# Scatter stage of a graph network kernel: VectorE's instructions cut into shorter pieces, one-hots moved, four tables in place of five

## The chip, the cores and the metric

The kernel runs on one core of one Trainium2 chip. A core has five engines with queues of their own: TensorE (PE in the profile), VectorE (DVE), ScalarE (ACT), GpSimd (POOL) and SyncE (SP). The metric is the time of one execution on the device, in microseconds (us).

## What is computed

Four layers over a graph of 3125 nodes with 64 features and 103125 directed edges, sorted by their end `dst`. The change lies in what layers 0 and 1 sum over the edges, by the edge's other end `src`:

```python
cdiff = jnp.abs(curvature[row] - curvature[col])[:, None]      # layer 0, row = src, col = dst
gate = jax.nn.sigmoid(cdiff * W_curv[:, 0] + b_curv)
msg = x[col] * gate
summed = jax.ops.segment_sum(msg, row, num_segments=N)
cnt = jax.ops.segment_sum(jnp.ones((msg.shape[0], 1), msg.dtype), row, num_segments=N)
...
sums = jax.ops.segment_sum(edge_attr, src, num_segments=n_nodes)   # layer 1
```

Both sums and the count go to the same node, so an edge is one row of 129 numbers (64 + 64 + 1) that is added to row `src` of a table. Layer 2 (five SAGE convolutions, max and mean over incoming edges) and layer 3 follow and are not touched.

## The kernel before

The stages run one after the other: prep, scatter (about 140 to 1618 us), nodes, the SAGE layers, the last layer. Each stage is one block in which every engine has a program of its own, written out in order; semaphores tie them together. There is no scheduler.

**Scatter.** The edges lie as 128 partitions x 810 columns. A column of 128 edges is a tile; 27 tiles (`TC`) are a chunk, and there are 30 chunks (`NCH`). One step of the loop handles one chunk, two steps are one round of the hardware loop. Sources are random, so a tile's 128 rows must be added to 128 places. That is done in two ways:

- The first 20 tiles of a chunk (`SENT`) go through GpSimd. A tile can name a node twice, which one accumulating DMA doesn't add up, so VectorE compares every pair of a tile (`compare`, L947, giving `same`), TensorE multiplies `same` with the rows (L1112) so that each row holds the sum of its node, ScalarE copies the result from PSUM (L845), and all but one of the equal rows are sent to a spare row (`count`, L957, and `index_rows`, L971 to L975). GpSimd then issues one indirect DMA for each tile (L1166), which adds 128 rows in DRAM. The DMAs go round `NT` = 5 tables; the next on the same table waits until the one before has landed.
- The last 7 tiles (`SUMMED`) go through TensorE: VectorE writes a one-hot of 3072 columns for each (`node_hot`, L893; two buffers, `HOTS`), and TensorE multiplies it with the rows' three bf16 parts, 18 matmuls of 512 columns (L1094). The 53 nodes beyond 3072 and the counts have small one-hots (`extra_hots`, L902 and L904); `leave_rest` (L919) and `low_part` (L926) subtract the upper parts.

The messages need the gate: `find` (L935, L940) and `curvature` (L965, L966) look up the source's curvature, `fill_lines` (L982, L985) carries the destination's row along, `gate_arguments` (L993 to L997) and ScalarE's sigmoid make the gate, `gated` (L1007) multiplies.

VectorE's order in a step for chunk i is: index rows of i, fill lines, one-hot 3 of chunk i-1, gate arguments, one-hot 4, find of i+1, one-hot 5, compare of i+1, one-hot 6, gated, extra one-hots, leave_rest, one-hot 0 of chunk i, low_part, the first half of count, one-hot 1, the second half, one-hot 2, add_extra, curvature of i+1.

The waits that matter: a one-hot waits until TensorE has freed its buffer. `index_rows` waits at L975 for `sent`, which GpSimd's queue raises (L1170) once all DMAs of the chunk two back have landed, and ScalarE's copies into `sums` wait for it too. GpSimd waits for the index rows, for each tile's sums and for the table. SyncE loads the next chunk's tiles as soon as `compare` has read the old ones.

**Nodes.** Table 0 and the `NT` others (one holds TensorE's sums) are loaded and added by VectorE (L1230).

A few lines of GpSimd's program, in which NT sets the distance of two DMAs on one table:

```python
pool.wait_ge(table_done[at % NT], g * (16 * 2 * SENT // NT) + 16 * (at // NT + 1))
pool.sem_inc(stepped, 1)
pool.indirect_dma_start(
    tables[at % NT], bass.IndirectOffsetOnAxis(ap=to_row[:, k, i:i + 1], axis=0),
    sums[:, k, i, :], None, compute_op=ALU.add).then_inc(table_done[at % NT], 16)
if i == NT - 1:
    pool.sem_inc(sent[1 - k], 1)
```

## Time and profile before

| | |
|---|---|
| median of 3 runs | 6617.23 us (6609.86 to 6621.86) |
| profiled execution | 6619.77 us, of which the span is 6618.0 |
| busy in the span | PE 5575.5 us, VectorE 5301.5, GpSimd 4612.0, ScalarE 2754.8 |
| window 600 to 1400 (scatter) | PE 655.1 of 800 us, VectorE 638.1, ScalarE 262.1, GpSimd 697.0 |
| TensorE's granted clock there | 0.89 of full speed |
| DMA engines there | 61% busy, 98 GB/s |

The profile is of one execution. A timeline row gives start, duration, engine, line, operation, output and inputs, and in brackets how long the engine had been idle and what released it. Rows of the same kind that follow one another are merged (x10). Rows that follow each other at once overlap by some 0.08 us in their durations. GpSimd's durations are rough; start-to-start times are not.

### The profile page before, as it was taken

Reading aid. Unit: us, or ns where it says so; the run is one execution under the profiler, and the core shown is the slowest. Engines: PE = TensorE matmul, PEld = TensorE weight load, DVE = VectorE, ACT = ScalarE, POOL = GpSimd, SP = SyncE. Lnnn points to the kernel's source line nnn. Section 1 sums busy time; section 2 is a strip of 40 time slices with the busy share of each in tenths; the row PEclk is TensorE's granted clock in tenths of the full one; section 3 lists DMA queues with packets and bytes.
Section 4 is the critical chain, followed back from the end, with each engine's and each line's share of the span. In section 5 each row is a group of like instructions: output and inputs, shape, how many; then the busy total and the mean of one; then the engine's idle time right before and its main releaser. Section 6 shows DMA issues by size and latency. Waiting matters only on the chain. (4 is left out here: it accounts for less than half of the span.)

```text
span 6618.0 us, 161892 instructions
## 1 busy us (share of the span) xinstructions
PE 5575.5 (84%) x61949; PEld 4101.6 (62%) x61949; DVE 5301.5 (80%) x10283; ACT 2754.8 (42%) x2244; POOL 4612.0 (70%) x3938
## 2 busy tenths in 40 slices
PE   1788887885599987999799997999889996699995
PEld 0444444443477776777677775777667775455554
DVE  3878787873599997999789996999889996666663
ACT  0333333331155553555445553555545553232331
POOL 3688888886177766777577775777667774477772
PEclk7888888887699997999899997999989997788886
DMA  8656565655033332333233332333323332122220
GB/s 299 112 93 104 93 102 94 103 94 89 25 116 118 123 108 81 118 114 125 91 92 124 116 122 70 114 125 116 111 80 116 123 118 74 39 79 75 76 79 24
DMA packets 401954, 673.50 MB, mean 102 GB/s; under 512 B 204837, under 2 KB 282960, under 8 KB 380805
## 3 DMA queue, kind: packets, MB, share of 16 engines
q0 software_dynamic: 194192, 165.76, 16.0%
q1 hardware_dynamic: 181246, 209.60, 12.2%
q10 hardware_dynamic: 26382, 296.81, 11.1%
q14 instruction: 107, 0.88, 0.0%
q8 instruction: 27, 0.44, 0.0%
HBM read 294.43 MB, written 377.45 MB: 102 GB/s over the span
## 5 line engine op out<-in xcount | busy, mean ns | idle before, releaser
L241 POOL DMA_INDIRECT sage_edges_got<-h_rows,all_index x2550 | 2600.4, 1020 | 1067.6 <-issue 1062.7
L299 PE MATMUL sage_edges_ps_feat<-sage_edges_hots,all_parts 125*64 125x320 bf16 x45000 | 3121.5, 300 | 184.4 <-DVE sage_edges_hots L263 174.9
L299 PEld LDWEIGHTS sage_edges_ps_feat<-sage_edges_hots,all_parts 125*64 125x64 bf16 x45000 | 2565.5, 110 | 722.3 <-DVE sage_edges_hots L263 261.0
L263 DVE TENSOR_SCALAR sage_edges_hots<-all_picked_src,all_node_id 125x1280 bf16<-125x1280 f16 x3750 | 1881.2, 565 | 115.4 <-PE sage_edges_ps_feat L299 56.7
L1166 POOL DMA_INDIRECT table<-scatter_sums,scatter_to_row x600 | 1228.6, 2048 | 249.9 <-issue 126.8
L1094 PE MATMUL scatter_ps_node<-scatter_sum_hots,scatter_row_parts 128*128 128x512 bf16 x3780 | 1006.2, 404 | 180.3 <-DVE scatter_sum_hots L893 179.8
L1377 ACT ACTIVATE sage_edges_both<-sage_run_max 128x1728 f32<-128x1728 f32 x150 | 497.2, 3315 | 714.6 <-DVE sage_run_max L1409 710.3
L241 POOL DMA_INDIRECT last_edges_got<-h_rows,all_index x570 | 568.0, 996 | 324.5 <-issue 298.2
L1094 PEld LDWEIGHTS scatter_ps_node<-scatter_sum_hots,scatter_row_parts 128*128 128x128 bf16 x3780 | 381.3, 103 | 532.4 <-DVE scatter_sum_hots L893 203.5
L1380 ACT ACTIVATE sage_edges_both<-sage_run_sum 128x1728 f32<-128x1728 f32 x150 | 496.5, 3310 | 504.7 <-DVE sage_run_sum L1409 504.7
L275 PE MATMUL last_edges_ps_feat<-last_edges_hots,all_parts 125*64 125x512 bf16 x4500 | 565.2, 416 | 27.2 <-DVE last_edges_hots L263 27.1
L1409 DVE TENSOR_TENSOR_SCAN sage_run_sum<-sage_edges_mask_sum,sage_edges_ps_work 128x1792 f32<-128x1792 bf16 x150 | 582.9, 3886 | 5.1
L1409 DVE TENSOR_TENSOR_SCAN sage_run_max<-sage_edges_mask_max,sage_edges_ps_work 128x1792 f32<-128x1792 bf16 x150 | 582.9, 3886 | 5.2
L263 DVE TENSOR_SCALAR last_edges_hots<-all_picked_src,all_node_id 125x1024 bf16<-125x1024 f16 x750 | 341.4, 491 | 171.6 <-PE last_edges_ps_feat L275 164.0
L275 PEld LDWEIGHTS last_edges_ps_feat<-last_edges_hots,all_parts 125*64 125x64 bf16 x4500 | 269.2, 120 | 302.7 <-issue 67.2
L845 ACT ACTIVATE scatter_sums<-scatter_ps_mixed 128x129 f32<-128x129 f32 x600 | 167.0, 278 | 618.4 <-PE scatter_ps_mixed L1112 618.4
L1371 ACT ACTIVATE sage_edges_ps_work<-sage_edges_got 128x1088 f32<-128x1088 f32 x150 | 315.6, 2104 | 141.2 <-DMA sage_edges_got<-h_rows,all_index 141.2
L1112 PEld LDWEIGHTS scatter_ps_mixed<-scatter_rows,scatter_same 128*128 128x128 f32 x1200 | 252.3, 211 | 108.9 <-ACT scatter_sums L845 15.0
L1364 ACT ACTIVATE sage_edges_mask_max<-all_keep_big 128x1792 bf16 (+1 forms) x150 | 254.6, 1698 | 109.2 <-ACT sage_edges_both L1380 109.2
L893 DVE TENSOR_SCALAR scatter_sum_hots<-scatter_col_id,all_src_c 128x3072 bf16<-128x3072 f16 x210 | 222.6, 1061 | 78.8 <-PE scatter_ps_node L1094 72.1
L1366 ACT ACTIVATE sage_edges_mask_sum<-all_keep 128x1792 bf16 (+1 forms) x150 | 252.2, 1682 | 0.0
L1112 PE MATMUL scatter_ps_mixed<-scatter_rows,scatter_same 128*128 128x129 f32 x1200 | 250.9, 293 | 0.0
(353 smaller groups left out, 4485.3 us busy)
## 6 DMA issues: line engine op xcount, KB each, us to landing
scan_rows<-sage_edges_both ACTq DMA_DIRECT2D x150, 1728.0 KB
all_picked_src<-by_tile SPq DMA_DIRECT2D x180, 320.0 KB
sage_edges_got<-h_rows,all_index POOLq DMA_INDIRECT x2550
first_rows<-prep_zero SPq DMA_DIRECT2D x30, 877.5 KB
scatter_filled<-first_rows SPq DMA_DIRECT2D x30, 877.5 KB, 15.8
scatter_rows<-in_edge SPq DMA_DIRECT2D x30, 864.0 KB, 6.3
sum_rows<-last_edges_both ACTq DMA_DIRECT2D x30, 864.0 KB
scatter_tile_hi<-hi_by_tile SPq DMA_DIRECT2D x30, 843.8 KB
```

What stands on the lines that cost most here:

```text
L241: pool.indirect_dma_start(got[:, k, i, :], None, rows, bass.IndirectOffsetOnAxis(ap=index[:, k, i:i + 1], axis=0)).then_inc(self.gathered[ ...
L263: nc.vector.tensor_scalar(hots[:, (k * NA + a) % RING, :], tile_src[0:NB, k, PICKED - self.xt:PICKED, :].rearrange("b t e -> b (t e)"), no ...
L275: ins = nc.tensor.matmul(ps_feat[side * D:(side + 1) * D, 0:SIDE_LAST * P], parts[:, a, s, :], hots[:, (k * NA + a) % RING, at:at + SIDE_L ...
L299: return nc.tensor.matmul(ps_feat[side * D:(side + 1) * D, q, 0:SPAN], parts[:, a, s, :], hots[:, (k * NA + a) % RING, at:at + SPAN], star ...
L1094: ins = nc.tensor.matmul(ps_node[:, p, :], row_parts[:, k, i, s, :], sum_hots[:, (k * SUMMED + i) % HOTS, p * 512:(p + 1) * 512], start=Fa ...
L1112: nc.tensor.matmul(ps_mixed[:, j % 2, BESIDE:BESIDE + RW], same[:, k, j, :], rows[:, k, j, :], start=True, stop=True).then_inc(summed, 1)
L1166: pool.indirect_dma_start(tables[at % NT], bass.IndirectOffsetOnAxis(ap=to_row[:, k, i:i + 1], axis=0), sums[:, k, i, :], None, compute_op ...
L1364: nc.scalar.activation(mm3, bc(keep_big[:, bass.ds(i, 1), :], [P, D, W1]), ACT.Copy).then_inc(masks, 1)
L1371: nc.scalar.activation(in3[:, :, 1:1 + source_rows.tp], got[:, k, :, :].rearrange("p t f -> p f t"), ACT.Copy).then_inc(source_rows.used[k ...
L1377: nc.scalar.activation(both[:, :, 0:D].rearrange("p t f -> p f t"), max3[:, :, 1:W1], ACT.Copy).then_inc(rows_ready, 1)
L1380: nc.scalar.activation(both[:, :, D:2 * D].rearrange("p t f -> p f t"), sum3[:, :, 1:W1], ACT.Copy).then_inc(rows_ready, 1)
L1409: v.tensor_tensor_scan(out[:], mask[:], turned, 0.0, keeps, joins).then_inc(scanned, 1)
```

## The change

Six edits, all in the scatter stage, and one constant that the nodes stage shares:

- `node_hot` writes its 3072 columns as two instructions of 1536.
- `extra_hots`: L902 works on 6 tiles and 1 tile (318 and 53 columns) in place of 7; L904 on 3, 3 and 1 (375, 375, 125 columns).
- `leave_rest` and `low_part`: pieces of 2, 2, 2 and 1 tiles in place of 3, 3 and 1.
- `find` (its second part, L940) and `curvature` (both parts): three pieces of 9 tiles.
- The order in a step: one-hot 3 stands ahead of the index rows, 4 behind fill_lines, 5 behind gate_arguments, 6 behind find. `before_hot(7)` and `before_hot(8)` write nothing, since there are 7 one-hots (0 to 6); so none stands between compare and gated. compare is called in two halves that follow each other directly.
- `NT` is 4: four tables for GpSimd and one for TensorE's sums. `sent` is raised at i = 3 in place of 4.

```diff
...
-NT = 5
+NT = 4
...
+SHORT = 3
+PAIR = 2
...
                     def node_hot(c, k, i):
...
-                        v.tensor_scalar(sum_hots[:, (k * SUMMED + i) % HOTS, :], col_id[:, 0:FULL * 512],
-                                        src_c[:, bass.ds(c * TC + (SENT + i), 1)], None,
-                                        ALU.is_equal).then_inc(sum_hot_made, 1)
+                        for n0, n in pieces(FULL * 512, FULL * 256):
+                            ins = v.tensor_scalar(sum_hots[:, (k * SUMMED + i) % HOTS, n0:n0 + n], col_id[:, n0:n0 + n],
+                                                  src_c[:, bass.ds(c * TC + (SENT + i), 1)], None, ALU.is_equal)
+                        ins.then_inc(sum_hot_made, 1)
...
                     def extra_hots(c, first):
...
-                        at = bass.ds(c * TC + SENT, SUMMED)
-                        v.tensor_tensor(rest_hot[:], bc(col_id[:, FULL * 512:N].unsqueeze(1), [P, SUMMED, REST]),
-                                        bc(src_c[:, at].unsqueeze(2), [P, SUMMED, REST]), ALU.is_equal).then_inc(extra_made, 1)
-                        v.tensor_tensor(hot_hi[:], bc(count_h[:].unsqueeze(1), [P, SUMMED, NB]),
-                                        bc(src_hi[:, at].unsqueeze(2), [P, SUMMED, NB]), ALU.is_equal).then_inc(extra_made, 1)
+                        for t0, n in pieces(SUMMED, 2 * SHORT):
+                            at = bass.ds(c * TC + (SENT + t0), n)
+                            ins = v.tensor_tensor(rest_hot[:, t0:t0 + n, :],
+                                                  bc(col_id[:, FULL * 512:N].unsqueeze(1), [P, n, REST]),
+                                                  bc(src_c[:, at].unsqueeze(2), [P, n, REST]), ALU.is_equal)
+                        ins.then_inc(extra_made, 1)
+                        for t0, n in pieces(SUMMED, SHORT):
+                            at = bass.ds(c * TC + (SENT + t0), n)
+                            ins = v.tensor_tensor(hot_hi[:, t0:t0 + n, :], bc(count_h[:].unsqueeze(1), [P, n, NB]),
+                                                  bc(src_hi[:, at].unsqueeze(2), [P, n, NB]), ALU.is_equal)
+                        ins.then_inc(extra_made, 1)
...
                     def add_extra(c):
...
                     def leave_rest(c, k):
...
-                        for t0, n in pieces(SUMMED, GR):
+                        for t0, n in pieces(SUMMED, PAIR):
...
                     def low_part(c, k):
...
-                        for t0, n in pieces(SUMMED, GR):
+                        for t0, n in pieces(SUMMED, PAIR):
...
-                        link(v.tensor_tensor(hot_lo[:, k, :, :], bc(count_h[:, 0:NA].unsqueeze(1), [P, TC, NA]),
-                                             bc(src_lo[:, bass.ds(c * TC, TC)].unsqueeze(2), [P, TC, NA]), ALU.is_equal))
-
-                    def compare(c, k):
-
-                        dve.wait_ge(same_free, c + 1)
-                        for i in range(SENT):
+                        for t0, n in pieces(TC, PIECE):
+                            ins = v.tensor_tensor(hot_lo[:, k, t0:t0 + n, :], bc(count_h[:, 0:NA].unsqueeze(1), [P, n, NA]),
+                                                  bc(src_lo[:, bass.ds(c * TC + t0, n)].unsqueeze(2), [P, n, NA]),
+                                                  ALU.is_equal)
+                        link(ins)
+
+                    def compare(c, k, i0, i1):
+
+                        if i0 == 0:
+                            dve.wait_ge(same_free, c + 1)
+                        for i in range(i0, i1):
...
-                        ins.then_inc(same_made, 1)
+                        if i1 == SENT:
+                            ins.then_inc(same_made, 1)
...
                     def count(c, k, i0, i1):
...
                     def curvature(c, k, link):
...
-                        link(v.tensor_tensor(picked[:], picked[:], hot_lo[:, k, :, :], ALU.mult))
-                        v.tensor_reduce(curv_src[:, k, :], picked[:], AX, ALU.add).then_inc(pick_used, 1)
+                        for t0, n in pieces(TC, PIECE):
+                            ins = v.tensor_tensor(picked[:, t0:t0 + n, :], picked[:, t0:t0 + n, :],
+                                                  hot_lo[:, k, t0:t0 + n, :], ALU.mult)
+                        link(ins)
+                        for t0, n in pieces(TC, PIECE):
+                            ins = v.tensor_reduce(curv_src[:, k, t0:t0 + n], picked[:, t0:t0 + n, :], AX, ALU.add)
+                        ins.then_inc(pick_used, 1)
...
                     def index_rows(c, k, q, link):
...
                     def step(i, k, q, link, first=False, last=False):
+                        def before_hot(j):
+                            if not first and j < SUMMED:
+                                node_hot(i - 1, 1 - k, j)
+
+                        before_hot(3)
...
-                        if not first:
-                            node_hot(i - 1, 1 - k, 3)
+                        before_hot(4)
...
-                        if not first:
-                            node_hot(i - 1, 1 - k, 4)
+                        before_hot(5)
...
-                        if not first:
-                            node_hot(i - 1, 1 - k, 5)
+                        before_hot(6)
...
-                            compare(i + 1, 1 - k)
-                        if not first:
-                            node_hot(i - 1, 1 - k, 6)
+                            compare(i + 1, 1 - k, 0, SENT // 2)
+                        before_hot(7)
+                        if not last:
+                            compare(i + 1, 1 - k, SENT // 2, SENT)
+                        before_hot(8)
...
-                    compare(0, 0)
+                    compare(0, 0, 0, SENT)
...
```

VectorE's program at the start of a step in the loop, before (the curvature ends, the loop begins, the index rows are made up to L975):

```order
L966 TENSOR_REDUCE scatter_curv_src<-scatter_picked 128x27
L1050 UNCONDITIONAL_BRANCH
L971 TENSOR_SCALAR scatter_dup<-scatter_dup 128x20
L87 ISA
L972 ISA
L972 SCALAR_TENSOR_TENSOR scatter_diff<-all_src_f,scatter_spare,scatter_dup 128x20
L87 REGISTER_ALU
L974 REGISTER_ALU
L975 TENSOR_TENSOR scatter_to_row<-all_src_f,scatter_diff 128x20
```

and now (L984 is the old L966, L990 to L994 the old L971 to L975, L896 the one-hots):

```order
L984 TENSOR_REDUCE scatter_curv_src<-scatter_picked 128x9 x3
L1073 UNCONDITIONAL_BRANCH
L1073 ISA
L896 ISA
L896 TENSOR_SCALAR scatter_sum_hots<-scatter_col_id,all_src_c 128x1536 x2
L990 TENSOR_SCALAR scatter_dup<-scatter_dup 128x20
L89 ISA
L991 ISA
L991 SCALAR_TENSOR_TENSOR scatter_diff<-all_src_f,scatter_spare,scatter_dup 128x20
L89 REGISTER_ALU
L993 REGISTER_ALU
L994 TENSOR_TENSOR scatter_to_row<-all_src_f,scatter_diff 128x20
```

The one-hot 3 of the chunk before moved from behind the scans to ahead of the index rows, in two halves.

VectorE's program from the end of compare to the extra one-hots, before (`same` is compare's output, `rows` the gated products', `rest_hot` and `hot_hi` the extra one-hots):

```order
L947 TENSOR_SCALAR scatter_same<-scatter_tile_src,all_src_c 128x128
L892 REGISTER_ALU
L893 ISA
L893 TENSOR_SCALAR scatter_sum_hots<-scatter_col_id,all_src_c 128x3072
L1007 TENSOR_TENSOR scatter_rows<-scatter_gate,scatter_fill_out 128x3x64 x2
L1007 TENSOR_TENSOR scatter_rows<-scatter_gate,scatter_fill_out 128x64
L1007 TENSOR_TENSOR scatter_rows<-scatter_gate,scatter_fill_out 128x3x64 x6
L1007 TENSOR_TENSOR scatter_rows<-scatter_gate,scatter_fill_out 128x2x64
L902 ISA
L902 TENSOR_TENSOR scatter_rest_hot<-scatter_col_id,all_src_c 128x371
L904 ISA
L904 TENSOR_TENSOR scatter_hot_hi<-all_count_h,all_src_hi 128x875
```

and now (L960 is the old L947, L1026 the old L1007, L906 and L912 the old L902 and L904):

```order
L960 TENSOR_SCALAR scatter_same<-scatter_tile_src,all_src_c 128x128
L1026 TENSOR_TENSOR scatter_rows<-scatter_gate,scatter_fill_out 128x3x64 x2
L1026 TENSOR_TENSOR scatter_rows<-scatter_gate,scatter_fill_out 128x64
L1026 TENSOR_TENSOR scatter_rows<-scatter_gate,scatter_fill_out 128x3x64 x6
L1026 TENSOR_TENSOR scatter_rows<-scatter_gate,scatter_fill_out 128x2x64
L906 ISA
L906 TENSOR_TENSOR scatter_rest_hot<-scatter_col_id,all_src_c 128x318
L906 ISA
L906 TENSOR_TENSOR scatter_rest_hot<-scatter_col_id,all_src_c 128x53
L912 ISA
L912 TENSOR_TENSOR scatter_hot_hi<-all_count_h,all_src_hi 128x375
```

The one-hot between them is gone, the products are as they were, and what follows them comes in more pieces.

## Rows read from the trace of the kernel before

**Rows 1.** Page, groups: line engine op out<-in count | busy, mean ns | idle before.

```profile
L1166 POOL DMA_INDIRECT table<-scatter_sums,scatter_to_row x600 | 1228.6, 2048 | 249.9 <-issue 126.8
```

**Rows 2.** List of line L1166: durations in ns; times from issue to landing.

```profile
L1166 POOL DMA_INDIRECT table<-scatter_sums,scatter_to_row x600: 1544/1654/9667, 200.7 to 1610.2; - x150
...
DMA to landing us min/median/max: 3.2/3.4/15.1
```

**Rows 3.** Timeline of GpSimd: start, us, instruction [idle before]; first and last long one.

```profile
227.34 8.70 POOL L1166 DMA_INDIRECT table<-scatter_sums,scatter_to_row  x1 [0.30 <-issue]
...
1502.29 8.70 POOL L1166 DMA_INDIRECT table<-scatter_sums,scatter_to_row  x1 [0.30 <-issue]
```

**Rows 4.** Timeline of 838.5 to 850, GpSimd and VectorE.

```profile
839.67 1.01 DVE L893 TENSOR_SCALAR scatter_sum_hots<-scatter_col_id,all_src_c 128x3072 bf16<-128x3072 f16 x1
839.87 8.70 POOL L1166 DMA_INDIRECT table<-scatter_sums,scatter_to_row  x1 [0.30 <-issue]
...
840.60 3.95 DVE L1007 TENSOR_TENSOR scatter_rows<-scatter_gate,scatter_fill_out 128x192 f32<-128x192 f32 x10
...
844.47 0.53 DVE L902 TENSOR_TENSOR scatter_rest_hot<-scatter_col_id,all_src_c 128x371 bf16<-128x371 f16 x1
...
844.93 1.06 DVE L904 TENSOR_TENSOR scatter_hot_hi<-all_count_h,all_src_hi 128x875 bf16<-128x875 bf16 x1
845.91 1.21 DVE L919 TENSOR_TENSOR scatter_rows<-scatter_rows,scatter_row_parts 128x384 f32<-128x384 f32 x3
...
847.04 1.01 DVE L893 TENSOR_SCALAR scatter_sum_hots<-scatter_col_id,all_src_c 128x3072 bf16<-128x3072 f16 x1
```

**Rows 5.** Timeline of the last step, 1545 to 1560, the same engines.

```profile
1547.37 4.00 DVE L1007 TENSOR_TENSOR scatter_rows<-scatter_gate,scatter_fill_out 128x192 f32<-128x192 f32 x10
...
1549.19 7.11 POOL L1166 DMA_INDIRECT table<-scatter_sums,scatter_to_row  x1 [0.30 <-issue]
```

**Rows 6.** Timeline of two places with a one-hot before find.

```profile
878.90 1.00 DVE L893 TENSOR_SCALAR scatter_sum_hots<-scatter_col_id,all_src_c 128x3072 bf16<-128x3072 f16 x1
...
879.01 4.38 POOL L1166 DMA_INDIRECT table<-scatter_sums,scatter_to_row  x1 [0.30 <-issue]
...
927.65 1.01 DVE L893 TENSOR_SCALAR scatter_sum_hots<-scatter_col_id,all_src_c 128x3072 bf16<-128x3072 f16 x1
...
928.16 1.92 POOL L1166 DMA_INDIRECT table<-scatter_sums,scatter_to_row  x1 [0.30 <-issue]
928.58 1.36 DVE L935 TENSOR_SCALAR scatter_turned_hot<-scatter_tile_hi,all_lane 125x1152 bf16<-125x1152 f16 x3
...
929.87 0.85 DVE L940 TENSOR_TENSOR scatter_hot_lo<-all_count_h,all_src_lo 128x675 bf16<-128x675 bf16 x1
```

**Rows 7.** Waits in 600 to 1400: us in total, times, longest us.

```profile
DVE scatter_to_row L975 <- POOLq L1170: 95.4, 17, 8.7
...
DVE scatter_sum_hots L893 <- PE scatter_ps_node L1094: 29.6, 17, 3.2
DVE scatter_dup L971 <- issue: 26.1, 8, 3.5
```

**Rows 8.** Timeline of VectorE at 244 to 247, and of ScalarE at 810.

```profile
244.24 1.02 DVE L893 TENSOR_SCALAR scatter_sum_hots<-scatter_col_id,all_src_c 128x3072 bf16<-128x3072 f16 x1 [1.89 <-PE scatter_ps_node L1094]
...
247.17 0.18 DVE L971 TENSOR_SCALAR scatter_dup<-scatter_dup 128x20 f32<-128x20 f32 x1
...
810.58 0.28 ACT L845 ACTIVATE scatter_sums<-scatter_ps_mixed 128x129 f32<-128x129 f32 x1 [0.59 <-PE scatter_ps_mixed L1112]
```

**Rows 9.** Timeline of the next stage, 2003 to 2006, VectorE and GpSimd.

```profile
2003.92 2.60 DVE L263 TENSOR_SCALAR sage_edges_hots<-all_picked_src,all_node_id 125x1280 bf16<-125x1280 f16 x5
2004.58 1.11 POOL L241 DMA_INDIRECT sage_edges_got<-h_rows,all_index  x1 [0.30 <-issue]
```

**Rows 10.** Timeline of VectorE in the nodes stage, additions of the tables.

```profile
1653.17 7.07 DVE L1230 TENSOR_TENSOR nodes_acc<-nodes_acc,nodes_part 125x3225 f32<-125x3225 f32 x2 [62.94 <-DMA nodes_part<-table]
1660.41 10.63 DVE L1230 TENSOR_TENSOR nodes_acc<-nodes_acc,nodes_part 125x3225 f32<-125x3225 f32 x3 [0.17 <-DMA nodes_part<-table]
```

## The prediction, made before the change was timed

> **What bounds the kernel now.** I read the page first, then the scatter stage by itself, since the diff touches nothing that runs later except the number of tables. The page's costliest lines put GpSimd's L1166 there [rows 1]: 600 indirect DMAs that add rows into the tables, 2048 ns each on average, 249.9 us idle before them. The list of one line [rows 2] says that the shortest takes 1544 ns and half of them under 1654, so the mean is carried by a few long ones, up to 9667 ns. In the timeline there is always 0.30 us between one and the next. These are 599 x 0.30 = 180 of the 249.9 us idle, and the other 70 lie ahead of the first. So from the first at 200.7 to the end of the last at 1611.8, 1411 us in all, GpSimd never waits for work: it is the bound of the stage. A step is one chunk of 27 tiles, 20 of them sent through GpSimd: its floor is 20 x (1.55 + 0.305) = 37.1 us. What is over it is 600 x (2.048 - 1.55) = 298 us, 9.9 us for each of the 30 steps.
>
> Where does the excess lie? Following GpSimd in time, 28 of the 600 instructions take 8.7 to 9.7 us, one in each steady step, the first at 227.34 and the last at 1502.29 [rows 3]. They hold 28 x 7.3 = 204 us of the 298. With four of 3 to 7 us it is 217 us, and 82 us (2.7 us a step) are spread over the rest as 0.1 to 0.9 us each.
>
> What do the long ones wait for? [rows 4] shows one with VectorE beside it. It begins at 839.87, 0.20 us after a one-hot of 3072 columns (L893) had begun, and ends at 848.57. In between VectorE runs without a gap: the gating products L1007, L902, L904, L919, another one-hot, and after it the first gap, at 848.05. SyncE's large loads begin at the same moment, so they could be the cause; the last step tells them apart. There SyncE has no next chunk to load, and the wait is there again, 7.11 us, beginning inside L1007 and ending after the same run of instructions [rows 5]. So it is VectorE's unbroken run that holds GpSimd, not the loads.
>
> A one-hot alone does less: at 928.16 GpSimd's instruction begins 0.51 us after a one-hot and takes 1.92 us, though three 1152-column instructions follow with no gap; at 879.01 it begins 0.11 us after one and takes 4.38 us, until the gap behind L940 [rows 6]. GpSimd is let in at the end of an instruction of VectorE if it came late in it, and misses it if it came early in a long one, and then waits for a gap or for a change of kind. I see the pattern in the counts: of the instructions that began 0.3 to 0.7 us after a one-hot all took under 2.2 us; of those that began 0.1 to 0.2 us after one and had a long successor behind it, all 31 took over 3.
>
> VectorE itself is not short of time. In the window 600 to 1400 it waits 95.4 us in 17 steps at L975 for GpSimd's queue (the row list of a chunk may be rewritten only when the chunk two back has landed) and 29.6 us for TensorE to free a one-hot buffer [rows 7]. All of that follows GpSimd's pace: a step is 800 / 17 = 47.1 us, of which 95.4 / 17 = 5.6 are VectorE's wait at L975. **VectorE's own step is thus 47.1 - 5.6 = 41.5 us**, the next bound. (Every second step has 26.1 / 8 = 3.3 us in it at the loop's end, before L971.)
>
> **The change, part by part.**
>
> Cost of the pieces on VectorE. Start to start, a 3072-column one-hot takes 0.93 us (839.67 to 840.60 [rows 4]) and a 1152-column one 1.29 / 3 = 0.43 (928.58 to 929.87 [rows 6]): 0.13 us fixed. Two halves of 1536 take 1.06. Seven one-hots a step: +0.9 us. For two-input instructions 875 columns take 0.98 and 371 take 0.46 [rows 4]: 0.07 us fixed. The split of L902 adds one piece, L904 two, the subtractions one each, L940, L965 and L966 two each, 11 x 0.07 = +0.8 us. Together **+1.7 us a step on VectorE**, 50 us in the stage. It hides under the 5.6 us wait at L975 as long as GpSimd's step stays above 43.2 us; if that cover goes, it counts in full.
>
> The one-hots' places. One-hot 3 now stands ahead of the index rows, that is ahead of the wait for GpSimd's queue, 4 behind the scans, 5 behind the gate arguments, 6 behind find; none stands between the comparison and the gating products any more. Ahead of L975 it must wait for TensorE to finish one-hot 1. Between the sums, which come 0.59 + 0.28 = 0.87 us apart, TensorE needs 6 x 0.87 us for a one-hot, and frees number 1 about 5.2 us after number 0; VectorE, let into one-hot 2 at 244.24, is at L971 at 247.17, 2.9 us later, 3.4 with the added pieces [rows 8]. So 1.8 us of wait appears in front of L971, hidden in every second step by the 3.3 us at the loop's end: +0.9 us a step on average if VectorE is the bound, nothing if GpSimd is. Bounds 0 and 1.8. Who is queued behind it: L975 and through it GpSimd's list, which is used over 30 us later, so nobody is late. TensorE waits less for one-hots, but is not the bound. VectorE's step becomes 41.5 + 1.7 + 0.9 = **44.1 us** (43.2 to 45.0).
>
> The long wait of GpSimd. The one-hot in front of the gating products was what GpSimd's instruction missed in 28 steps; it is gone, and so is the 1 us length. Pieces of about this kind and length run in the next stage: five of 1280 columns in 2.60 us, back to back, and GpSimd's gathers beside them take 1.11 us against 0.94 [rows 9]; in 1900 to 3000 us over 300 gathers met such runs and none took over 1.33. So I take it that a halved one-hot is never missed. What is left is a request that falls into L1007 itself, whose 10 pieces are unchanged. For this I have one instruction, the 7.11 us one: it missed. Against it, all that fell into L926's pieces (24, 1.73 us each) or into the scans (over 50, at most 2.1) were let in at the next boundary. If it is let in, the stage's long wait is 0 to 1 us; if it misses, it waits until the run breaks, which the short ends (53, 125 and 128 columns) may bring forward from 7.0 us behind L1007's start to 4.3. The value I take is 2 us a step in place of 7.3, between the ends 0.5 and 7. The 2.7 us of small waits: the one-hots' share (about half) shrinks with their length, the extra pieces add boundaries: 2.5 us, bounds 2 and 3.5.
>
> Four tables. A table's DMA must have landed before the table's next one, now four intervals later instead of five, 4 x 1.86 = 7.4 us. Half of them land within 3.4 us of their start, the latest in 15.1 [rows 2]. That one can only be an 8.7 us one with SyncE's loads in flight, 15.1 - 8.7 = 6.4 behind its end; a short one there would land after 1.55 + 6.4 = 8.0 us, 0.6 too late. I take 0.5 us a step, bounds 0 and 1. In the stage behind, the five additions of 3.5 us (7.07 + 10.63 us [rows 10]) become four: -3.5 us, and up to -3.5 more if the first begins earlier because there is one table less to load. Together -5 us (-3.5 to -7).
>
> GpSimd's step is then 37.1 + 2 + 2.5 + 0.5 = 42.1 us, below VectorE's 44.1. **VectorE becomes the bound**, 47.1 - 44.1 = 3.0 us a step less, over 28 steps 84 us; GpSimd, no longer a whole chunk behind at the end, gives some 5 us more. 84 + 5 + 5 = 94; I take off 4 for steps in which a long wait still strikes: 90. The profiled execution took 6619.8 us (span 6618.0, 1.8 around it), so it would take 6530; it is 2.5 us above the median of 6617.2, so the forecast is **6528 us**. Its own range, from 43.2 to 45.0 a step, is 6500 to 6556.
>
> One rule speaks against my reading. The row shows waits of 7 us through some 16 instructions of VectorE, most with two inputs [rows 4, 5]. The Trainium skill, "SBUF — State Buffer", section "Who interferes with whom", says that whoever starts first holds the shared port pair for its whole instruction and the other is blocked until that one ends, and that a two-input tensor_tensor hinders only a GpSimd instruction that reads SBUF. By that rule GpSimd would be let in at the end of the first one-hot, its step today would be 37.1 + 2.7 = 39.8 us, and VectorE's 41.5 would already be the bound. The trace agrees for the short waits and not for the long ones; the sum goes by the rows.
>
> **The rivals.**
>
> A, half of it: the request falls into L1007 and misses in most steps. Then GpSimd stays the bound, and the wait runs from a random point in the first 1.86 us of L1007 to the second one-hot 7.0 us on: 6.0 us instead of 7.3. With 0.2 less in small waits and 0.5 more for the tables that is 1.0 us a step, 30 us, or 2.7 us more a step, 111 us, which VectorE's 44.1 caps at 84, if the 53-column piece ends it at 4.3. Between them, 45 us and 5 for the tables: 6567. For it: the 7.11 us row. Against it: L926 and the scans.
>
> B, nothing moves: the phase in which GpSimd arrives is set by its own queue through L975, and it settles where one wait of 7 us remains in each step; only the one-hots' small waits shrink, and the tables' 0.5 eats that. 5 us from the tables, nothing else: 6612, between 6600 and 6625. This is also the case of the change not doing what it says.
>
> C, slower: the long wait stays and a second one comes in the same step. The place is one-hot 5, which now stands directly in front of find: what GpSimd misses there costs 4.38 - 1.55 = 2.8 us [rows 6], and is seen in two steps of 30 today. With it in each step and 1 us for the tables, 3.8 x 28 = 106, less 5: up to 6718, and half of it, 6665, if it strikes every second step. It decides from the point at which a step's waits sum to more than 9.9 us. For it: GpSimd and VectorE are locked in phase, so that what happens once happens in every step. Against it: the halved one-hots.
>
> **How the numbers follow.** My forecast 0.50, A 0.21, B 0.12, C 0.13, and 0.04 for a gain beyond the forecast's range (VectorE's extra pieces cheaper than 0.07 us). A measurement of this kernel can tell about 0.2%, 13 us, from no change. Faster: 0.50 + 0.21 + 0.04 + a quarter of B = 0.78; same: the rest of B = 0.09; slower 0.13. The range reaches from 6500 through A to B's upper end, 6625, and leaves out C and the 0.04. The likeliest case and its range are given above.
>
> **What would show it.** Right: no instruction of L1166 over 5 us in most steps, its mean near 1.70 us instead of 2.05 and, as it is then not the bound, idle times over 0.30 before it with ScalarE's sums as releaser; VectorE's wait at the index rows near 0; a step of about 44 us. The long wait alone is read from L1166's longest. A would show instructions of 6 to 7.5 us beginning inside the gating products, B the same 8.7 us ones, C two long ones a step. Four tables: waits of L1166 for its own DMAs, and four additions of 3.52 us. Wrong would be above all the step from "late requests are let in" to L1007: it rests on two other kinds of instruction.

## The result, and the profile after

| | before | after |
|---|---|---|
| median | 6617.5 us (7 runs, 6609.9 to 6622.6) | 6645.3 us (7 runs, 6633.8 to 6663.7) |
| span of the profiled execution | 6618.0 us | 6652.3 us |

The ratio is 1.0045, 95% interval 1.0033 to 1.0056: the change costs 28 us. The forecast was 6528 us, the range 6500 to 6625. The lines that answer to [rows 1] and [rows 2]; on the page, and in the list of the one line (L1189 is the old L1166):

```profile
L1189 POOL DMA_INDIRECT table<-scatter_sums,scatter_to_row x600 | 1213.4, 2022 | 297.7 <-issue 132.2
```

```profile
L1189 POOL DMA_INDIRECT table<-scatter_sums,scatter_to_row x600: 1543/1570/10411, 199.9 to 1642.1; - x150
its engine sat idle before it (us, times) until:
  issue: 132.2, 414
  ACT scatter_sums L847: 129.0, 112
  DMA table<-scatter_sums,scatter_to_row: 36.4, 74
...
DMA to landing us min/median/max: 3.2/3.4/15.5
```

The median fell from 1654 to 1570 ns, so the small waits have shrunk as meant; the mean is still 2022, so long ones remain; and the idle time before the line rose from 249.9 to 297.7 us. The last DMA starts at 1642.1 in place of 1610.2: all but a few us of the loss lies in the scatter stage. The timeline of after, first GpSimd alone near the start, then VectorE and GpSimd in a steady step, then VectorE in the nodes stage (start, us, engine, line, instruction; answers to [rows 3, 4, 6, 10]):

```profile
231.06 8.04 POOL L1189 DMA_INDIRECT table<-scatter_sums,scatter_to_row  x1 [0.31 <-issue]
...
984.16 4.89 POOL L1189 DMA_INDIRECT table<-scatter_sums,scatter_to_row  x1 [0.30 <-issue]
984.24 1.14 DVE L896 TENSOR_SCALAR scatter_sum_hots<-scatter_col_id,all_src_c 128x1536 bf16<-128x1536 f16 x2
...
985.30 1.36 DVE L944 TENSOR_SCALAR scatter_turned_hot<-scatter_tile_hi,all_lane 125x1152 bf16<-125x1152 f16 x3
...
986.59 0.99 DVE L950 TENSOR_TENSOR scatter_hot_lo<-all_count_h,all_src_lo 128x225 bf16<-128x225 bf16 x3
987.81 1.15 DVE L896 TENSOR_SCALAR scatter_sum_hots<-scatter_col_id,all_src_c 128x1536 bf16<-128x1536 f16 x2 [0.24 <-DVE scatter_hot_lo L950]
...
993.14 3.96 DVE L1026 TENSOR_TENSOR scatter_rows<-scatter_gate,scatter_fill_out 128x192 f32<-128x192 f32 x10
993.15 8.23 POOL L1189 DMA_INDIRECT table<-scatter_sums,scatter_to_row  x1 [0.30 <-DMA table<-scatter_sums,scatter_to_row]
...
997.54 1.20 DVE L912 TENSOR_TENSOR scatter_hot_hi<-all_count_h,all_src_hi 128x375 bf16<-128x375 bf16 x3
998.66 1.29 DVE L928 TENSOR_TENSOR scatter_rows<-scatter_rows,scatter_row_parts 128x256 f32<-128x256 f32 x4
...
999.87 1.37 DVE L896 TENSOR_SCALAR scatter_sum_hots<-scatter_col_id,all_src_c 128x1536 bf16<-128x1536 f16 x2
...
1001.16 1.28 DVE L935 TENSOR_TENSOR scatter_row_parts<-scatter_rows,scatter_row_parts 128x256 bf16<-128x256 f32 x4
...
1684.83 14.19 DVE L1253 TENSOR_TENSOR nodes_acc<-nodes_acc,nodes_part 125x3225 f32<-125x3225 f32 x4 [67.99 <-DMA nodes_part<-table]
```

Two waits stand in one step where there was one. The first starts 0.08 us ahead of one-hot 5, which now stands directly in front of find, and lasts 4.89 us. Less the 1.55 us that an undisturbed one takes, it is let in at 987.50, where L950 ends and VectorE has a gap of 0.24 us. The second starts at 993.15 with the first product and is let in at 993.15 + 8.23 - 1.55 = 999.83, after ten products, two L906, three L912 and four L928, as the next one-hot starts: the run of [rows 4], in more pieces and with no one-hot in front. Reckoned in the same way the wait of [rows 4] ended at 847.02, also as the one-hot behind the subtraction starts, and not at the gap at 848.05 that the prediction named. So do 24 of the 28 long waits of before. The other four (9.63 to 9.67 us) sat out that one-hot too and ended in the gap behind it. The waits on the engines in 600 to 1400 us (us in total, times, longest), for [rows 7]:

```profile
DVE scatter_to_row L994 <- POOLq L1193: 57.7, 14, 8.1
...
DVE scatter_sum_hots L896 <- PE scatter_ps_node L1117: 51.7, 24, 3.2
POOL table L1189 <- ACT scatter_sums L847: 36.7, 59, 2.7
POOL table L1189 <- DMA table<-scatter_sums,scatter_to_row: 16.2, 36, 2.4
```

VectorE still waits for GpSimd's queue, so GpSimd still sets the pace. **The account of GpSimd** from its first start to its last end, with each of the 600 durations less 1.55 as its wait and each idle time over 0.305 as idle: before 1411 us = floor 1113 + waits over 3 us 217 + small waits 82 + idle 0; after 1444 = 1113 + 248 + 35 + 48. Long waits +31, small waits -46, idle +48: +33 us. The nodes stage gives back 4: the additions end 59.2 us after GpSimd's last DMA before (1671.0 - 1611.8) and 55.4 after (1699.0 - 1643.6). Of the 34 us between the two spans this leaves 6, further on, that I did not follow up.

### The profile page after: what moved, and what is told of

Read it like the earlier page. It is cut to its first block and busy times, and to the rows that moved or that the text cites. A ratio compares the mean times of both kernels' runs of the same rounds, so it can differ in the third digit from the quotient of the medians.

```text
span 6652.3 us, 162568 instructions
## 1 busy us (share of the span) xinstructions
PE 5580.9 (84%) x61949; PEld 4108.7 (62%) x61949; DVE 5356.0 (81%) x10822; ACT 2754.3 (41%) x2244; POOL 4603.9 (69%) x3937
## 5 line engine op out<-in xcount | busy, mean ns | idle before, releaser
L1189 POOL DMA_INDIRECT table<-scatter_sums,scatter_to_row x600 | 1213.4, 2022 | 297.7 <-issue 132.2
L896 DVE TENSOR_SCALAR scatter_sum_hots<-scatter_col_id,all_src_c 128x1536 bf16<-128x1536 f16 x420 | 254.3, 647 | 165.5 <-PE scatter_ps_node L1117 117.5
L1135 PEld LDWEIGHTS scatter_ps_mixed<-scatter_rows,scatter_same 128*128 128x128 f32 x1200 | 236.6, 197 | 94.0 <-issue 7.5
L1495 POOL DMA_INDIRECT sage_agg<-scan_rows,all_end_row x125 | 133.3, 1066 | 160.7 <-POOLq L1365 124.1
```

The source lines that it names most:

```text
L896: ins = v.tensor_scalar(sum_hots[:, (k * SUMMED + i) % HOTS, n0:n0 + n], col_id[:, n0:n0 + n], src_c[:, bass.ds(c * TC + (SENT + i), 1)], ...
L1189: pool.indirect_dma_start(tables[at % NT], bass.IndirectOffsetOnAxis(ap=to_row[:, k, i:i + 1], axis=0), sums[:, k, i, :], None, compute_op ...
```

## The experiments

All in one table. "Waits over 3 us" counts L1166's instructions (by whichever line number) longer than 3 us, with the sum of what is over 1.55; "small" is the same sum of the others; "idle" is as above; "step" is the mean distance of VectorE's index rows in the loop. All four are from the profiled execution of each kernel. The ratio is of the mean times, against runs of before made beside them (their medians were 6618.3, 6620.1 and 6619.0 us), so it differs a little from the quotient of two medians in this table; differences between two experiments are good to some 15 to 25 us.

| kernel | median us | ratio to before (95%) | waits over 3 us | small | idle | step |
|---|---|---|---|---|---|---|
| before | 6617.5 | 1 | 32: 217 | 82 | 0 | 47.2 |
| after | 6645.3 | 1.0045 (1.0033, 1.0056) | 48: 248 | 35 | 48 | 48.2 |
| e2 pieces, old places, 5 tables | 6661.4 | 1.0061 (1.0039, 1.0084) | 53: 302 | 33 | 0 | 48.7 |
| e7 the same, one-hots whole | 6636.6 | 1.0027 (1.0015, 1.0039) | 30: 222 | 88 | 0 | 47.7 |
| e5 new places only | 6613.9 | 0.9988 (0.9977, 0.9999) | 30: 190 | 100 | 0 | 46.9 |
| e3 four tables only | 6630.0 | 1.0016 (1.0005, 1.0027) | 31: 212 | 83 | 17 | 47.7 |
| e1 after, five tables | 6576.0 | 0.9951 (0.9918, 0.9985) | 35: 197 | 41 | 10 | 45.5 |
| e10 products read in order | 6557.5 | 0.9906 (0.9890, 0.9923) | 30: 166 | 78 | 0 | 45.5 |
| e4 before, two gaps | 6539.2 | 0.9873 (0.9853, 0.9893) | 41: 83 | 113 | 31 | 44.8 |
| e6 after, five tables, two gaps | 6575.6 | 0.9933 (0.9915, 0.9952) | 9: 30 | 84 | 131 | 45.7 |
| e9 after, two gaps | 6570.0 | 0.9931 (0.9913, 0.9949) | 6: 20 | 81 | 153 | 46.0 |
| e8 before, gaps at 3 places | 6534.8 | 0.9867 (0.9847, 0.9887) | 0 | 110 | 98 | 44.3 |
| e11 before, four gaps | 6520.4 | 0.9856 (0.9834, 0.9877) | 18: 31 | 95 | 66 | 43.6 |
| e12 the same, longer pieces | 6518.0 | 0.9848 (0.9829, 0.9868) | 24: 38 | 131 | 29 | 43.8 |

### The pieces: e2 and e7

e2 is after with `NT = 5` and the one-hots where they were (against after, part):

```diff
-                        before_hot(3)
                         index_rows(i, k, q, link)
                         fill_lines(i, link)
-                        before_hot(4)
+                        old_hot(3)
...
-NT = 4
+NT = 5
```

> The short pieces alone: five tables, and one-hots 3 to 6 where they stood before (6 between the comparison and the gating products, 5 behind find). If the new places made the second long wait (4.8 us, seen in 23 steps of the changed kernel), it goes: one wait of about 8 us a step stays, 28 of them 195 us instead of 248, and the small waits stay at the changed kernel's 35 us instead of 82. GpSimd's excess is then 240 us, 59 below the kernel before: about 6560 us. If the second wait belongs to the pieces and not to the places, it is seen here too, and the time is that of the run with five tables.

Its timeline, VectorE and GpSimd, a steady step:

```profile
942.30 4.88 POOL L1185 DMA_INDIRECT table<-scatter_sums,scatter_to_row  x1 [0.30 <-issue]
942.38 1.14 DVE L896 TENSOR_SCALAR scatter_sum_hots<-scatter_col_id,all_src_c 128x1536 bf16<-128x1536 f16 x2
...
951.09 1.14 DVE L896 TENSOR_SCALAR scatter_sum_hots<-scatter_col_id,all_src_c 128x1536 bf16<-128x1536 f16 x2
951.29 9.08 POOL L1185 DMA_INDIRECT table<-scatter_sums,scatter_to_row  x1 [0.30 <-DMA table<-scatter_sums,scatter_to_row]
952.14 3.96 DVE L1026 TENSOR_TENSOR scatter_rows<-scatter_gate,scatter_fill_out 128x192 f32<-128x192 f32 x10
```

44 us slower than before. The request at 951.29 came 0.20 us into the first of two halves of a one-hot and was missed, as it was at a whole one. This refutes the sentence "a halved one-hot is never missed". And a second wait, of 4.88 us, stands in 24 of the 30 steps, at a place where the order is the old one: the halved one-hot in front of find. e7 takes only the halving back:

```diff
-                        for n0, n in pieces(FULL * 512, FULL * 256):
-                            ins = v.tensor_scalar(sum_hots[:, (k * SUMMED + i) % HOTS, n0:n0 + n], col_id[:, n0:n0 + n],
-                                                  src_c[:, bass.ds(c * TC + (SENT + i), 1)], None, ALU.is_equal)
-                        ins.then_inc(sum_hot_made, 1)
+                        v.tensor_scalar(sum_hots[:, (k * SUMMED + i) % HOTS, :], col_id[:, 0:FULL * 512],
+                                        src_c[:, bass.ds(c * TC + (SENT + i), 1)], None,
+                                        ALU.is_equal).then_inc(sum_hot_made, 1)
```

> The run with the pieces alone (6661 us, 24 waits of 4.9 us and 27 of 9 to 10) with the one-hots whole again. If the halved one-hots bring the second wait (GpSimd's instruction begins 0.08 us ahead of the first half in all 24), it goes, the long wait of 8.7 stays and the time is about 6610 us. If any shift of phase brings it, waits of about 4.4 us stay in 20 or more steps: 6645 to 6665 us.

6636.6: in this kernel the halving costs 25 us by the medians and 22 by the ratios, give or take 17; GpSimd's account has 24. With whole one-hots only one second wait (4.5 us) is left, and 29 of 8.7 to 9.9 us. The halving does shrink the small waits, from 88 to 33 us, which the forecast had reckoned at a few; the 24 second waits, 24 x 3.3 = 79 us, cost more. The other pieces cost the remaining 19 us (e7 against before). GpSimd's account has 11 of them: 5 of long waits, since the run that it sits out is longer, 8.96 us in place of 8.70, and 6 of small ones. The rest was not followed up.

It is not the length of the halves that brings the second wait, but where the request falls. In e2 it starts 0.08 us ahead of this one-hot in 24 of 28 steps, in e7 0.51 us into it in 26 of 28, where it takes 1.92 us as in [rows 6]. A whole one-hot is missed in the same way when the request comes 0.08 us ahead of it: e4, below, has five such, all of 4.57 us. The timeline of one of them, VectorE and GpSimd:

```profile
304.97 4.57 POOL L1167 DMA_INDIRECT table<-scatter_sums,scatter_to_row  x1 [0.30 <-ACT scatter_sums L845]
305.05 1.01 DVE L893 TENSOR_SCALAR scatter_sum_hots<-scatter_col_id,all_src_c 128x3072 bf16<-128x3072 f16 x1
305.98 1.36 DVE L935 TENSOR_SCALAR scatter_turned_hot<-scatter_tile_hi,all_lane 125x1152 bf16<-125x1152 f16 x3
```

So the halving shifted the engines against one another until the request fell there.

### The places: e5

Against before, the first and the last of the moves:

```diff
+                        before_hot(3)
                         index_rows(i, k, q, link)
...
-                        if not first:
-                            node_hot(i - 1, 1 - k, 6)
+                        before_hot(7)
```

> The kernel before with the one-hots' new places and nothing else (whole instructions, five tables). If the edits add up, the places are worth what separates the run with all but four tables from the run with the pieces alone, 6576 - 6661 = -85 us: 6533 us. If they don't, because the long wait in the products' run stays whatever stands in front of it and VectorE's step grows by the wait for TensorE ahead of the index rows, then one wait of about 8 us a step remains and the time is 6590 to 6620 us.

The places alone are worth 8 us by the ratio (the interval: 1 to 15) and 4 to 6 by the medians, at the edge of what can be told from nothing. 24 steps have a wait of 7.8 us and four of 8.7: without the one-hot in front the same wait begins 0.9 us later in the same run and ends at the same place. So the one-hot was not the cause of the wait, only the part of the run that stood first.

### The tables: e3 and e1

e3 is before with four tables, e1 is after with five:

```diff
-NT = 5
+NT = 4
```

```diff
-NT = 4
+NT = 5
```

> The kernel before with four tables and nothing else. If the number of tables costs what the changed kernel's trace shows behind its long waits (about 1.5 us for each), then + 28 x 1.5 = 42 us, - 5 us in the nodes stage: about 6655 us, and idle times over 0.30 us stand right behind each wait of 8.7 us. If they came from the changed phase, the time is 6612 us.

> The changed kernel with five tables again. Theory 1, the tables: behind every long wait GpSimd now idles 1 to 3 us more, 47.5 us in all, because a DMA on one of four tables has not landed; with five these idle times fall back to 0.30 us each, and the nodes stage takes 4 to 7 us more. About 6645 - 48 + 5 = 6602 us. Theory 2, the places of the one-hots alone: the idle time only takes up slack, GpSimd and VectorE lock again, and the time stays between 6635 and 6655 us.

In the old order the fourth table costs 12 us: GpSimd has 17 us of new idle time and 4 us less of waits; in the new one 69 us (after against e1; 62 by the ratios, give or take 23). In the new order the waits over 3 us fall with the fifth table from 48 to 35 (those of 4.4 to 4.9 us from 19 to 6) and the idle time from 48 to 10 us. In e1 VectorE's waits at the index rows are gone from the window's list, and it is the bound, at 45.5 us a step: e6, below, takes away most of GpSimd's long waits and the time stays where it is (6575.6 against 6576.0). The six runs of e1 spread from 6568 to 6632 us, far wider than those of any other kernel here; the trace is of one at 6577, and what made the slower ones slower is not shown. Since the time of one step is no longer the one that GpSimd's queue dictates, the two engines drift against one another and the second wait strikes in every fifth step only. I take the drift to be the reason; that the one follows from the other was not tried by itself.

### What ends the long wait: e10 and e4

Two readings were left of why the products are never interrupted: that their second input is read with a stride, or that the run has no gap. e10 reads the same number of elements in order:

```diff
+                    by_tile3 = fill_out[:, 0:TC * D].rearrange("p (t f) -> p t f", f=D)
...
-                                                      out3[:, 0:D, 1 + t0:1 + t0 + n].rearrange("p f t -> p t f"), ALU.mult)
+                                                      by_tile3[:, t0:t0 + n, :], ALU.mult)
```

> The kernel before, with the gating products reading their second input in the order in which it lies in memory. This leaves out the transposing view, so the products are of the wrong numbers; all else is the same. If the strided input is what lets no request in between the products, GpSimd is let in at the next boundary as in the subtractions (1.73 us), the long wait shrinks to below 5 us and the time to about 6530 us. If any unbroken run of two-input instructions does it, the wait stays at 8.7 us, or 8 us if the products get shorter, and the time at 6600 to 6620 us.

The ten products take about 1.5 us less in all, the wait is 7.29 us in 28 steps in place of 8.70: shorter by the shorter run and still to its end. The stride is not the cause. (Its 1% is not to be had, since other numbers are multiplied.)

e4 is before with one line, a wait of VectorE on its own last result after each of the two groups of products, that is behind the third and behind the tenth:

```diff
                             ins.then_inc(done, 1)
+                            dve.wait_ge(done, c + 1)
```

> The kernel before with two short waits of VectorE for its own results, one behind the first three pieces of the gating products and one behind the last. Theory: the long wait lasts until VectorE's unbroken run has a gap, whatever GpSimd's instruction does. It then ends about 1.8 us behind its start and takes 3.3 us in place of 8.7; a second one may be caught in the other seven pieces, up to 3 us. 3 to 4 us a step less, until VectorE's own 41.5 + 0.4 us bound: 6510 to 6540 us, and no instruction of L1166 over 6 us. Rival, the wait is not ended by gaps but by the kind of instruction that follows (a one-hot): 8.7 us as before, and 6620 to 6630 us.

```profile
989.93 1.01 DVE L893 TENSOR_SCALAR scatter_sum_hots<-scatter_col_id,all_src_c 128x3072 bf16<-128x3072 f16 x1
990.13 3.27 POOL L1167 DMA_INDIRECT table<-scatter_sums,scatter_to_row  x1 [0.30 <-issue]
990.86 4.12 DVE L1007 TENSOR_TENSOR scatter_rows<-scatter_gate,scatter_fill_out 128x192 f32<-128x192 f32 x10
...
993.71 1.55 POOL L1167 DMA_INDIRECT table<-scatter_sums,scatter_to_row  x1 [0.30 <-issue]
995.12 0.55 DVE L902 TENSOR_TENSOR scatter_rest_hot<-scatter_col_id,all_src_c 128x371 bf16<-128x371 f16 x1
```

That is the timeline of e4, VectorE and GpSimd. The request comes 0.20 us into the one-hot, as at 839.87 in [rows 4], and is through after 3.27 us in place of 8.70, let in at 990.13 + 3.27 - 1.55 = 991.85, as the third product ends. VectorE has the same instructions in the same order. Taken singly, the fourth product starts 0.30 us behind the third where it was 0.18, with 0.03 us between the end of the one and the start of the other: this is all that the gap is. The kernel is 1.3% faster, 78 us. So a gap ends the wait, though no kind and no length of instruction was changed. The one-hot ahead of find says the same: requests that come 0.12 us into it take 4.37 to 4.38 us in before and e4 (seven) and, with a gap behind this one-hot, 2.31 to 2.32 us in e8, e11 and e12 (eight). One of e11, below, beside VectorE, whose next instruction starts 1.16 us behind the one-hot in place of 0.93:

```profile
654.73 1.01 DVE L893 TENSOR_SCALAR scatter_sum_hots<-scatter_col_id,all_src_c 128x3072 bf16<-128x3072 f16 x1
654.85 2.32 POOL L1170 DMA_INDIRECT table<-scatter_sums,scatter_to_row  x1 [0.30 <-issue]
655.89 1.53 DVE L935 TENSOR_SCALAR scatter_turned_hot<-scatter_tile_hi,all_lane 125x1152 bf16<-125x1152 f16 x3
```

That GpSimd is let in at gaps alone does not follow: 24 of the 28 long waits of before end as the one at 847.02 does, without one.

### After with the gaps: e6 and e9

e9 is after with the same one line; e6 has `NT = 5` besides.

```diff
+                            dve.wait_ge(done, c + 1)
```

> The changed kernel with five tables and with the two gaps in the gating products. In the run with five tables alone VectorE no longer waits for GpSimd's queue (0.12 us ahead of the index rows) and its step is 45.6 us. Theory: VectorE is then the bound, so the gaps shorten GpSimd's long waits from 8 to about 3 us and gain little, 6560 to 6576 us, with GpSimd idle for the difference. Rival: GpSimd is still the bound in most steps, and 28 x 4 us go: about 6480 us.

> The changed kernel, four tables included, with the two gaps in the gating products. Between four and five tables it was 6645 against 6576 us without gaps, with 47.5 us of idle time behind long waits and 23 second waits. Theory: four tables cost only where a long wait delays the landing and holds GpSimd the bound; with waits of 3 us they cost nothing, and the time is that of the five-table run with gaps or 4 to 7 us less by the nodes stage: 6565 to 6580 us. Rival: four tables hold GpSimd back by themselves (a DMA lands too late while SyncE's loads are in flight): 6600 us or more.

The waits on the engines in e9, 600 to 1400 us:

```profile
POOL table L1190 <- ACT scatter_sums L847: 104.1, 76, 8.6
...
DVE scatter_sum_hots L896 <- PE scatter_ps_node L1118: 68.4, 27, 3.2
...
POOL table L1190 <- DMA table<-scatter_sums,scatter_to_row: 21.8, 63, 1.5
```

The changed kernel with two gaps takes 6570, 75 us less than without. GpSimd now waits up to 8.6 us for the first sums of a chunk (120 of its 153 us of idle time stand ahead of a chunk's first DMA), and no row of VectorE's wait for GpSimd's queue is in the list: VectorE is the bound, as the prediction had it. And four tables are no dearer than five (6570.0 against 6575.6, about the 4 us of the nodes stage). But the place of the one-hots and the pieces lose here: e4, without either, is at 6539.

### A better version: e8, e11 and e12

e8 adds to e4 a gap behind the seventh of the ten products and one behind every one-hot. e11 keeps the three gaps of the products and has one more behind a single one-hot, number 4, ahead of find. e12 is e11 with longer pieces: products of 7, 10 and 10 tiles, subtractions whole. Some lines of e11 against before, and the last two of e12 against e11 (`link` raises a semaphore at the instruction that it is given and lets VectorE wait for it):

```diff
+                            dve.wait_ge(sum_hot_made, (i - 1) * SUMMED + 5)
...
+                                if t0 == 3 * GR:
+                                    link(ins)
...
-                        for t0, n in pieces(SUMMED, GR):
+                        for t0, n in pieces(SUMMED, SUMMED):
```

> The kernel before with gaps in more places: the two of the run with 6539 us, one more inside the last seven gating products, and one behind every one-hot. If unbroken runs are the cause of all waits over 3 us, those of 4.4 us ahead of find (11 there) go too, and none is over 3.5 us. The gaps cost VectorE about 0.1 us each, 0.8 us a step. GpSimd's step then falls below 43 us; VectorE's own 41.5 + 0.8 and TensorE's waits are near it, so the time is 6510 to 6535 us. If VectorE is already the bound with two gaps: 6539 + 24 = 6563 us.

> The kernel before with four gaps: behind the first three gating products, behind the seventh, behind the last, and behind one-hot 4, ahead of find. No wait over 3.5 us, as with a gap behind every one-hot, but VectorE's step 0.5 us shorter: about 6522 us. If the seven gaps behind one-hots cost nothing: 6535 us.

> The run with four gaps, with longer instructions between them: gating products of 7, 10 and 10 tiles in place of ten pieces, and both subtractions whole. If gaps matter and lengths don't, GpSimd's waits rise only as far as the distance between gaps, none over 3.5 us, and VectorE saves 11 pieces of about 0.05 us: 6505 to 6525 us. If lengths matter, GpSimd's waits grow by up to 1 us at each long piece and the time is 6540 us or more.

The list of GpSimd's line in e8, and of e12:

```profile
L1170 POOL DMA_INDIRECT table<-scatter_sums,scatter_to_row x600: 1544/1614/2709, 201.0 to 1520.0; - x150
```

```profile
L1171 POOL DMA_INDIRECT table<-scatter_sums,scatter_to_row x600: 1545/1655/3161, 199.3 to 1508.5; - x150
```

In e8 no wait over 3 us is left, VectorE never waits for GpSimd's queue, and its own step, 44.3 us with a gap after each one-hot, is the bound. Fewer gaps give e11, 43.6 us a step and 6520.4. e12 takes 6518.0, the same within its interval and the fastest time of this study, 1.5% under before: with the gaps there, pieces of 7 to 10 tiles are as good as pieces of 3, and its longest wait is 3.16 us.

## Why the prediction was wrong, step by step

- **GpSimd's waits bound the stage, and VectorE's unbroken run makes them**: right. e4 and e10 bear it out. The Trainium skill, "SBUF — State Buffer", section "Who interferes with whom", says that in VectorE's 2-port modes, which use a port pair shared with GpSimd, whoever issues first holds the pair for its whole instruction. Taken over to this case, GpSimd would be let in when one instruction of VectorE ends. The short waits agree (1.92 us for a request 0.51 us into a one-hot), the long ones don't: in after it sat through the 19 instructions from 993.14 on, all of them tensor_tensor. Here the measurement decides.
- **"A halved one-hot is never missed"**: wrong, and the step on which the sign turned. Halved ones were missed in front of the products and ahead of find, 24 times (e2; 25 us against e7), as whole ones are when the request falls at the same point (e4). What decides is that point, which the halving shifted, and not the length. The sentence rested on the gathers of another stage beside a run of five instructions of one kind [rows 9]; there GpSimd fetches rows, here it adds them, and no run of that stage was compared with one as long as this.
- **The long wait falls from 7.3 to 2 us a step**, with its step "late requests are let in" carried over to L1007: wrong. All waits over 3 us come to 248 / 30 = 8.3 us a step in after; the long one alone is 8.04 - 1.55 = 6.5 where it strikes in full (25 steps). Requests that met the first products sat the run out. What e5 adds: the one-hot in front was worth 0.9 us of wait, not all of it. The upper end, 7 us, was in the text as a bound; the value was taken from rows of other places without asking what gap or change of instruction stood close behind them.
- **Small waits 2.7 to 2.5 us**: the gain was put far too low; they are 35 / 30 = 1.2 us a step. This is the one gain that the pieces gave.
- **Four tables 0.5 us a step**: too little. GpSimd is idle 48 / 30 = 1.6 us a step in after. In the old order the tables cost 17 / 30 = 0.6, with gaps nothing. The nodes stage gave 3.8 us, four additions in 14.19, within -3.5 to -7.
- **VectorE's step 44.1 us and then the bound**: the mechanism right where GpSimd's waits allow it (e1 45.5, e6 45.7, e9 46.0), its size low by 1.4 to 1.9 us. Most of it is the term for the one-hots' places: VectorE waits for TensorE's buffers 63.7 us in 17.6 steps in e1 and 68.4 in 17.4 in e9, 3.6 and 3.9 us a step, against 29.6 / 17 = 1.7 before; +1.9 to 2.2 in place of +0.9. Not all of that is due to the places: in the old order, with VectorE less held up by GpSimd, the same wait is already 2.3 us a step (41.5 / 18.3 in e11), so some 0.6 of it was missing from the base of 41.5, which was read while GpSimd set the pace, and 1.3 to 1.6 belong to the places. The pieces were priced nearly right: two halves take 1.06 us from start to start (984.24 to 985.30), and VectorE is busy 2.0 us more a step in e1 than before, for +1.7. With nearly all waits over 3 us gone (e9) the changed kernel takes 6570, not 6528.
- **Rival C** named the place (one-hot 5 in front of find) and the price (2.8 us; it is 4.89 - 1.55 = 3.3), and gave 6665 for every second step. It strikes in 19 of 30 and the long wait stays. What C had not reckoned with are the small waits (-46 us) and that the other waits over 3 us shrink from 211 to 185 us, without the one-hot in front; so it came to 6645. Its chance, 0.13, was held down by the halved one-hots, which are what made it come. A, B and the forecast all leaned on the same sentence.

**Edits do not add.** From e2 to e1 the places are worth 85 us, from before to e5 some 4 to 8; the fourth table costs 12 us, 69 us or nothing. GpSimd and VectorE are tied by `sent`, so what is changed on one decides where in the other's run the next request falls. So a division of this change into pieces, places and tables has no fixed answer.

**Still open**: why a request that falls near the start of an instruction sits out the whole run while one that falls 0.5 us into it is through in 1.92 us [rows 6]; and why the long wait ends where the last subtraction gives way to the one-hot, with no gap to be seen there. Nor is it known why four of the 28 pass that point and end one one-hot later. No kernel here tells these apart.

## What to carry to other kernels

Where GpSimd issues DMAs beside a busy VectorE, look for the longest run of VectorE instructions with no idle time between them, not for the longest instruction. What helped here was to break the run with a wait on a result of its own, about 0.12 us each, at the few points where requests fall, and to leave the pieces long. Where two engines are locked by a semaphore, one part of an edit is not worth the same alone as with the others, so try each part both alone and taken out of the whole. The number of buffers between them (here the tables) mattered only as long as long waits made one engine late.

## What the runs showed that I had not expected

- A wait of VectorE on its own last result, which puts its next product 0.12 us later, takes a wait of 8.70 us to 3.27 (e4).
- Pieces of 53 and 64 columns (L906, L1026) do not break a run, as the 8.04 us of after show.
- The waits come in fixed lengths, as the runs do: 4.84 to 4.89 before find, 8.04 behind the first product, 8.70 (7.29 with faster products) behind the one-hot. In e10 the 28 long ones agree within 0.02 us.
- A shorter instruction can be worse: it left 55 us less of small waits and 79 us more of long ones (e7 against e2), by moving the point at which the requests fall.
- Requests meet the one-hot ahead of find almost only at six points, the same in every kernel: 0.28 or 0.08 us ahead of its start, or 0.12, 0.31, 0.51 or 1.29 us behind it. In e2, 24 of 28 fall at one point.
